# Down weights quantised in the attention stage, router logits in the FFN, last part laid out anew

## What was changed

- The V units stand behind the W units in the attention stage's list (68 units in 17 tiles instead of 44). They aren't transposed there, but stored to `wdq_d` in DRAM, and 24 DMA transposes bring them into `wdT` during the first units of the FFN.
- Casts of later weights to bf16 (GpSimd's queue) start with unit 60, one for each unit, instead of with unit 16, one for every other.
- The router's logits are made per tile in the FFN loop from a transposed row tile `zT`, and the last ones beside the last `down`; `route_masks` and `route_places` move from s = 2 and 3 to s = -1 and 0. Three of eight `wec` are loaded when the last gate/up matmul is done, the token rows lie in `wec` 3 and 4.
- `S0`, the first step with experts, goes from 11 to 9, and `S1`, the first step with gathers, from 34 to 30, one or two tiles in a step.
- `oT` has a place of its own and is loaded slice by slice from s = 29 on, with `wo1_sb` ahead; one slice stays behind the last step. A gather writes straight into `mo`, with four buffers instead of three for the second.

```diff
     units = [("W", m, sl) for m in range(2) for sl in range(ICH)]
+    units += [("V", sl, p) for sl in range(KC) for p in range(3)]
     NWA = len(units)
...
-            for _ in range(4):
-                if vs:
-                    units.append(("V",) + vs.pop(0))
...
-    S0 = 11
+    S0 = 9
-    S1 = 34
+    S1 = 30
     def combos_at(s):
-        return [T for T in (2 * (s - S1), 2 * (s - S1) + 1) if 0 <= T < NTM]
+        return [T for T in range(NTM) if S1 + 3 * T // 4 == s]
...  (SyncE: unit_tx)
             elif kind == "V":
-                dst = blocks(wdT[:, :], D)[:, HB[b][0] // 128:HB[b][0] // 128 + n, 128 * a:128 * (a + 1)]
+                e.wait_ge(sm("u_full"), i + 1)
+                e.dma_start(out=wdq_d[128 * a:128 * (a + 1), HB[b][0]:HB[b][0] + HB[b][1]],
+                            in_=ubig[i % R][:, 0:width(i)]).then_inc(sm("u_tx%d" % (i % R)), 16)
+                return
...
+        def z_load(t):
+            e.wait_ge(sm("xn1_st"), 16 * (t + 1))
+            wt(e, "z_mm", t - 1)
+            e.dma_start_transpose(blocks(zT[:, :]), blocks(xn1_d[128 * t:128 * (t + 1), :])).then_inc(sm("zT_tx"), 16)
...
+            if i > NWA:
+                for va, vb in vt[0:5]:
+                    n, o = HB[vb][1] // 128, HB[vb][0]
+                    e.dma_start_transpose(blocks(wdT[:, :], D)[:, o // 128:o // 128 + n, 128 * va:128 * (va + 1)],
+                                          blocks(wdq_d[128 * va:128 * (va + 1), o:o + 128 * n])).then_inc(sm("wd_tx"), 16)
+                vt = vt[5:]
+            if kind == "H" and b == 1 and a >= 5:
+                z_load(a - 4)
...
-        for c in range(KC):
-            e.dma_start(out=wec[c][:, 6 * D:8 * D].rearrange("p (t d) -> p t d", d=D),
-                        in_=xn1_d[WARM + 256 * c:WARM + 256 * (c + 1), :].rearrange("(t p) d -> p t d", p=128)).then_inc(
-                sm("xrow_ld"), 16)
...
+            if s == S1 - 1:
+                e.wait_ge(sm("e_mm"), 2 * NBLK)
+                e.wait_ge(sm("wo_c"), 16 * 4)
+                e.dma_start(out=wo1_sb[:], in_=wo1_d[:]).then_inc(sm("wo1_ld"), 16)
+                for c in range(5):
+                    oT_load(c)
+            if s in (31, 36):
+                oT_load((s - 1) // 5 - 1)
         o_store(NG - 1)
+        oT_load(KC - 1)
...
-        for c in range(KC):
-            e.dma_start(out=oT[:, T_MAIN * c:T_MAIN * (c + 1)], in_=o_d[128 * c:128 * (c + 1), :]).then_inc(sm("oT_ld"), 16)
-        e.dma_start(out=wo1_sb[:], in_=wo1_d[:]).then_inc(sm("wo1_ld"), 16)
...  (GpSimd)
-            if i >= 16 and i % 2 == 0 and done < len(CASTS):
+            if i >= NWA - 8 and done < len(CASTS):
                 cast(done)
...
+        e.wait_ge(sm("gu_mm"), 6 * NT)
+        for c in range(3):
+            wec_load(c)
...
+        for i in range(2):
+            e.wait_ge(sm("scat%d" % i), 16 * 16)
+            wec_load(3 + i)
...
-            e.indirect_dma_start(out=ga[T % 3][:], out_offset=None, in_=ys_d[:, :],
+            for dst, idx in ((mo[:, D * T:D * (T + 1)], idx1), (gb[T % 4][:], idx2)):
+                e.indirect_dma_start(out=dst, out_offset=None, in_=ys_d[:, :],
...  (TensorE)
+        def z_mm(t, out):
+            e.wait_ge(sm("zT_tx"), 16 * t)
+            e.matmul(out, onesr[0:1, :], bgr[0:1, :], start=True, stop=False)
+            for c in range(KC):
+                ins = e.matmul(out, zT[:, 128 * c:128 * (c + 1)], wg1_sb[:, NEXP * c:NEXP * (c + 1)],
+                               start=False, stop=(c == KC - 1))
+            ins.then_inc(sm("z_mm"), 1)
...
+                if j == 1 and t >= 6:
+                    e.wait_ge(sm("z_full"), t - 5)
                 gate_up(t, 2 * j)
                 gate_up(t, 2 * j + 1)
+                if j == 0 and t >= 6:
+                    e.wait_ge(sm("h_silu"), 6 * t)
+                    z_mm(t - 5, pp[4][:, 256:256 + NEXP])
```

More of the change, by code:

```diff
@@ L178, in build_program @@
     xn1T = alloc("D", "xn1T", (128, KC * TP), BF16)
+    wec = [alloc("D", "wec%d" % c, (128, NEXP * D), BF16) for c in range(3)]
     wim = [alloc("D", "wim%d" % i, (128, D), BF16) for i in range(4)]
@@ L213, in build_program @@
     ohm = alloc("D", "ohm", (128, NEXP * 128), BF16)
-    wec = [alloc("D", "wec%d" % c, (128, NEXP * D), BF16) for c in range(KC)]
+    wec += [alloc("D", "wec%d" % c, (128, NEXP * D), BF16) for c in range(3, KC)]
     free_group("D")
-    oT = alloc("F", "oT", (128, KC * TP), BF16)
-    gap1 = alloc("F", "gap1", (128, 4 * D), BF16)
+    x1r = [alloc("F", "x1r%d" % i, (128, D)) for i in range(4)]
+    gap1 = alloc("F", "gap1", (128, KC * TP - 8 * D), BF16)
     wo1_sb = alloc("F", "wo1_sb", (128, KC * D), BF16)
-    gap2 = alloc("F", "gap2", (128, 64 + 1536 + 1024 + 144 + 3 * D + 2 * D + 2 * D), BF16)
+    oT = alloc("F", "oT", (128, KC * T_MAIN), BF16)
+    gap2 = alloc("F", "gap2", (128, 4 * D + 4160 + 4096 + 1536 + 1024 + 144 + 3 * D + 4 * D), BF16)
     mo = alloc("F", "mo", (128, NTM * D))
-    ga = [alloc("F", "ga%d" % i, (128, D)) for i in range(3)]
-    gb = [alloc("F", "gb%d" % i, (128, D)) for i in range(3)]
-    x1r = [alloc("F", "x1r%d" % i, (128, D)) for i in range(3)]
+    gb = [alloc("F", "gb%d" % i, (128, D)) for i in range(4)]
     HB = [(0, 1024), (1024, 1024), (2048, 768)]
@@ L279, in build_program, with o_stored @@
     YB = [0, 4, 6]
-    S0 = 11
+    S0 = 9
     def blocks_at(s):
         return [b for b in (2 * (s - S0), 2 * (s - S0) + 1) if 0 <= b < NBLK]
-    S1 = 34
+    S1 = 30
     def combos_at(s):
-        return [T for T in (2 * (s - S1), 2 * (s - S1) + 1) if 0 <= T < NTM]
-    OST = [16 * ((4 * KC - 1 - i) // 3 + 1) for i in range(3)]
+        return [T for T in range(NTM) if S1 + 3 * T // 4 == s]
+    def o_stored(e, n):
+        for i in range(3):
+            wt(e, "o_st%d" % i, 16 * ((n - 1 - i) // 3 + 1))
     CASTS = [("wifg", i) for i in range(KC)] + [("we", i) for i in range(4 * NEXP)] + [("wo", i) for i in range(4)]
@@ L426, in xs_load @@
             if b == 0:
-                e.wait_ge(sm("scat"), 32 * 16)
+                e.wait_ge(sm("scat0"), 16 * 16)
+                e.wait_ge(sm("scat1"), 16 * 16)
             if b >= 3:
@@ L431, in xs_load @@
                 sm("xsT_ld%d" % (b % 3)), 16)
+        for i in range(NWA - R, NWA):
+            e.wait_ge(sm("u_tx%d" % (i % R)), 16 * (i // R + 1))
         s_load(0)
         s_load(1)
+        vt = [(a, b) for b in range(3) for a in range(KC)]
         for i in range(NWA, NU):
@@ L449, in sp_program @@
             xn1_load(t)
+        z_load(NT - 4)
         x1_store(NT - 3)
@@ L456, in sp_program @@
             xn1_load(t)
+        z_load(NT - 2)
         x1_store(NT - 1)
+        z_load(NT - 1)
         for t in range(13, NT):
@@ L460, in sp_program, with oT_load @@
         e.wait_ge(sm("mwarm_ld"), 16)
-        e.wait_ge(sm("b_free"), 1)
-        for c in range(KC):
-            e.dma_start(out=wec[c][:, 6 * D:8 * D].rearrange("p (t d) -> p t d", d=D),
-                        in_=xn1_d[WARM + 256 * c:WARM + 256 * (c + 1), :].rearrange("(t p) d -> p t d", p=128)).then_inc(
-                sm("xrow_ld"), 16)
+        def oT_load(c):
+            o_stored(e, 4 * (c + 1))
+            e.dma_start(out=oT[:, T_MAIN * c:T_MAIN * (c + 1)], in_=o_d[128 * c:128 * (c + 1), :]).then_inc(sm("oT_ld"), 16)
         for s in range(-3, NG):
@@ L474, in sp_program @@
                     wim_load(q)
-            if nb[1:]:
-                xs_load(nb[1])
+            for b in nb:
+                xs_load(b)
+            if s == S1 - 1:
[6 more added lines that the diff above has]
+                oT_load((s - 1) // 5 - 1)
         o_store(NG - 1)
+        oT_load(KC - 1)
         e.wait_ge(sm("i_mm"), NG)
@@ L480, in sp_program @@
         e.wait_ge(sm("g_mm"), 4 * KC)
-        for i in range(3):
-            e.wait_ge(sm("o_st%d" % i), OST[i])
-        for c in range(KC):
-            e.dma_start(out=oT[:, T_MAIN * c:T_MAIN * (c + 1)], in_=o_d[128 * c:128 * (c + 1), :]).then_inc(sm("oT_ld"), 16)
-        e.wait_ge(sm("h_sq"), 4 * KC)
-        e.wait_ge(sm("hc"), NG)
-        e.wait_ge(sm("wo_c"), 16 * 4)
-        e.dma_start(out=wo1_sb[:], in_=wo1_d[:]).then_inc(sm("wo1_ld"), 16)
-        e.wait_ge(sm("e_mm"), 2 * NBLK)
-        for T in range(NTM):
[L491 to L498, removed]
+        for T in range(NTM):
+            if T >= 4:
+                e.wait_ge(sm("y_full"), T - 3)
+            e.dma_start(out=x1r[T % 4][:], in_=x1_scr[WARM + 128 * T:WARM + 128 * (T + 1), :]).then_inc(
+                sm("xd_ld%d" % (T % 4)), 16)
+            if T >= 4:
+                e.dma_start(out=yout[128 * (T - 4):128 * (T - 3), :],
+                            in_=mo[:, D * (T - 4):D * (T - 3)]).then_inc(sm("y_st"), 16)
+        for T in range(NTM - 4, NTM):
             e.wait_ge(sm("y_full"), T + 1)
@@ L588, in act_program, with z_out @@
         s_out(NT - 1)
+        def z_out(T, n, src):
+            e.wait_ge(sm("z_mm"), T + n)
```

(114 more changed lines are left out.)

33 lines of the change are left out of this document (14 added, 19 removed).

## What the kernel has to compute

```python
x = L0_attn_x                                   # 2 x 8192 x 1024
xn = layernorm(x)
s = low_rank_attention(xn, Wq, bq, Wk, bk, We, Wr, Wc, bc, Wo, bo)
g = silu(fp4_ffn(xn, w_gate, w_up, w_down))     # 1024 -> 2816 -> 1024
x = x + s * g                                   # layer 0
xn = layernorm(x)
s = hgrn(xn, Wi, Wf, Wg, conv_i, conv_f, gnw, Wo)   # convolution, gated scan, rms norm, projection
g = silu(top2_of_8_experts(xn, We, be, Wg, bg))
x = x + s * g                                   # layer 1

def fp4_linear(x, w):      # blocks of 16 along the last dimension, scale = max|.|/6
    return einsum('bsk,nk->bsn', fp4_quant_dequant(x), fp4_quant_dequant(w))
def fp4_ffn(x, w_gate, w_up, w_down):
    return fp4_linear(silu(fp4_linear(x, w_gate)) * fp4_linear(x, w_up), w_down)
```

## Where the time went without the edit

| what | value |
|---|---|
| median of 3 runs | 2005.77 us (2004.86 to 2009.86) |
| profiled execution, its own time | 2008.38 us |
| its span | 2006.8 us (cores 1989.0 to 2006.8) |
| granted TensorE clock, mean | 0.823 on the slowest core |
| busy PE / DVE / ACT / POOL | 1219.6 / 1337.2 / 649.2 / 485.3 us |
| DMA | 299.30 MB, mean 149 GB/s |
| last expert matmul to last recurrence step | about 1815 to 1904 us |
| first final matmul | 1942.14 us |

### Its profile

The page is one execution under the profiler, slowest core; times in us unless marked ns, Lnnn a source line. Parts: engine busy times, 40 slices in busy tenths (PEclk is TensorE's granted clock), DMA queues, the critical chain, the costliest instruction groups (busy, mean ns, idle before and its releaser), DMA issues.

```text
span 2006.8 us, 22074 instructions; the slowest of 8 cores (1989.0 to 2006.8 us)
## 1 busy us (share of the span) xinstructions
PE 1219.6 (61%) x5795; PEld 553.2 (28%) x5795; DVE 1337.2 (67%) x1820; ACT 649.2 (32%) x1041; POOL 485.3 (24%) x344
## 2 busy tenths in 40 slices
PE   0157755764313129688778867954237998996228
PEld 0023322322101004333333333422113443442013
DVE  5799979994599866777677667636328444457723
ACT  1233423332121212333333333334215444445530
POOL 2211212121233223233323323241170000002326
PEclk9977877877757569898889888987668999998559
DMA  9668999995578754444523232279554555443578
GB/s 182 160 131 192 207 209 243 215 201 134 135 140 146 139 104 66 95 106 100 136 78 83 74 106 62 61 188 268 196 208 103 131 135 132 115 143 123 162 272 285
DMA packets 325261, 299.30 MB, mean 149 GB/s; under 512 B 259580, under 2 KB 264076, under 8 KB 323796
## 3 DMA queue, kind: packets, MB, share of 16 engines
q1 hardware_dynamic: 299428, 203.48, 41.8%
q0 software_dynamic: 14480, 73.96, 16.3%
q10 hardware_dynamic: 11232, 20.45, 3.3%
HBM read 193.84 MB, written 99.09 MB: 146 GB/s over the span
## 4 chain that ended last, share of the span: by engine, by line
PE 32%; DVE 25%; issue 16%; DMA 9%; SPq 7%; POOL 4%; ACT 3%; ACTq 1%; another core or an unknown queue 1%; DVEq 1%; POOLq 0%
PE pp L1411 7%; PE pp L1353 5%; DVE ubuf L839 5%; DVE uam L824 5%; PE pp L1299 5%; PE pp L1301 4%; PE pp L1230 4%; PE pp L1443 3%; DMA xnT<-xnbf 3%; PE pp L1316 2%; DVE uam L830 2%; DVE ubig L842 2%; SPq L415 2%; DVE usc L827 2%; POOL s_b L1115 2%
## 5 line engine op out<-in xcount | busy, mean ns | idle before, releaser
L1109 POOL TENSOR_TENSOR ubig<-ubig,usc 128x1024 bf16<-128x1024 bf16 (+1 forms) x136 | 250.9, 1845 | 971.5 <-DVE ubig L842 971.5
L1299 PE MATMUL pp<-wgT,xqT 128*128 128x512 bf16 (+1 forms) x816 | 312.7, 390 | 265.3 <-DVE ubuf L819 240.5
L1301 PE MATMUL pp<-wuT,xqT 128*128 128x512 bf16 (+1 forms) x816 | 310.8, 389 | 0.0
L1353 PE MATMUL pp<-xn1T,wim 128*128 128x512 bf16 (+1 forms) x896 | 206.3, 387 | 155.1 <-ACT slg L695 74.6
L509 ACT ACTIVATE ubig<-ubuf 128x1024 bf16<-128x1024 f32 (+1 forms) x136 | 138.1, 1016 | 363.7 <-DVE ubuf L832 326.5
L1316 PE MATMUL pp<-wdT,hqT 128*128 128x512 bf16 x748 | 172.1, 384 | 56.9 <-DMA wdT<-ubig 35.8
L824 DVE TENSOR_REDUCE uam<-ubuf 128x64 f32<-128x1024 f32 (+1 forms) x136 | 158.7, 1167 | 56.7 <-DMA ubuf<-wg_nat 22.4
L1299 PEld LDWEIGHTS pp<-wgT,xqT 128*128 128x128 bf16 x816 | 85.1, 104 | 370.1 <-issue 298.6
L940 DVE SCALAR_TENSOR_TENSOR ci<-rawi,conv_i_sb,ci 128x512 f32<-128x512 f32 (+1 forms) x120 | 80.5, 671 | 138.7 <-ACT ci L662 125.8
L842 DVE SCALAR_TENSOR_TENSOR ubig<-ubig,ubuf 128x1024 bf16<-128x1024 bf16 (+1 forms) x136 | 160.0, 1176 | 15.2 <-DVE ubuf L839 1.4
L832 DVE TENSOR_TENSOR ubuf<-ubuf,uam 128x1024 f32<-128x1024 f32 (+1 forms) x136 | 160.0, 1177 | 14.5 <-DVE uam L830 0.5
(11 more groups left out here) (183 smaller groups left out, 1825.6 us busy)
## 6 DMA issues: line engine op xcount, KB each, us to landing
ys_d<-ysh ACTq DMA_DIRECT2D x78, 256.0 KB, 3.4
xbuf<-xin SPq DMA_DIRECT2D x34, 512.0 KB, 5.4
weE_d<-WeE POOLq DMA_DIRECT2D x32, 512.0 KB, 6.4
wec<-weE_d POOLq DMA_DIRECT2D x8, 1536.0 KB
ubuf<-wg_nat SPq DMA_DIRECT2D x22, 512.0 KB, 4.0
ubuf<-wu_nat SPq DMA_DIRECT2D x22, 512.0 KB, 5.9
xs_d<-wq_sb SPq DMA_DIRECT2D x13, 768.0 KB, 5.6
s_scr<-s_t SPq DMA_DIRECT2D x17, 512.0 KB, 3.6
```

The source lines that it names most:

```text
L1109: e.tensor_tensor(out=out, in0=out, in1=each16(usc[r], nb), op=ALU.mult).then_inc(sm("u_full"), 1)
L1299: e.matmul(pp[2 * (s % 3)][:, 0:n], lhs, wgT[:, IFF * k + o:IFF * k + o + n], start=(k == 0), stop=(k == KC - 1))
L1301: ins = e.matmul(pp[2 * (s % 3) + 1][:, 0:n], lhs, wuT[:, IFF * k + o:IFF * k + o + n], start=(k == 0), stop=(k == KC - 1))
L1353: ins = e.matmul(pp[bank][:, 0:gn], wim[q % 4][:, 128 * c:128 * (c + 1)], xn1T[:, TP * c + go:TP * c + go + gn], start=(c == 0), stop=(c = ...
```

## Timing with the edit

Change in run time: +4.8%.

The kernel after takes 2110.07 us in the median of its runs, the kernel before 2007.82 us beside it: ratio 1.0478, interval 1.0426 to 1.053. It is slower by about 100 us. Some runs of any kernel here fall into a slower state of the chip; ratios and intervals leave these out, the medians do not. The profiled execution has a span of 2102.9 us on its slowest core; the cores lie between 2043.3 and 2102.9 us, before between 1989.0 and 2006.8.

The account below looks back on a forecast made before the run. A chain of stages with different limits: VectorE nearly full in attention, DMA engines too, and at the FFN start. 2006 + 105 - 155 + 8 - 30 - 30 = 1904, leaned up to 1912 us, range 1868 to 1962.

Parts of the forecast that it names:

- I add 105 us: Attention stage: the 24 down-weight units, 125 us of VectorE work moved there, lengthen it by 105 us.
- The free tenth: Attention stage: VectorE has about a tenth of its time free, a reason to add 105 us instead of 125.
- The later casts relieve attention: Attention stage: VectorE loses time to DMA that later casts relieve, a reason for adding 105 us; no separate size.
- FFN start -155 us: FFN start: two token tiles took 235 us with the units, about 80 without, so 155 us go.
- not 50: Attention and FFN start together: moving the down-weight units nets -50 us.
- Router logits add nine small matmuls per tile ... +8 us: FFN loop, near its limit: nine small logit matmuls more per tile cost 8 us.
- the start: -30 us: Recurrence start: logits and eight row loads leaving it shorten it by 30 us; experts start two steps sooner without stalling.
- "-30 us" at the end: End of kernel: output rows and weights load earlier, one slice of eight left after the last step, saving 30 us.
- stay hidden: Late recurrence steps: gathers start two steps earlier and their time stays hidden; no cost in the sum.
- The strongest way to slower: Attention +150 us, FFN start gives back only 120, late expert weights eat the rest: 2025 us; slower had 0.05.

## Afterwards

### Why the prediction was wrong

The forecast was 1912 us, with 5 chances in 100 for slower; the kernel took 2110 us, 100 us more than before. The main cause is that the router's logits moved into the FFN, where TensorE waits in order for their operand, together with casts (copies of later weights to bf16) that were delayed and crowded. With both put back, the steps' plan that hangs on the logits too, and everything else of the change kept, the kernel took 2024.64 us, 1.0046 of before, against 1.0478 with them. The casts' schedule alone brought it to 2046.8 us and the logits alone to 2054.78. The steps, in the order in which the prediction took them:

- *"I add 105 us" for 24 more weight units in attention: mis-sized.* The work was right: from 100 to 660 us of the new kernel VectorE was busy 470.8 us, and 344.6 us up to the end of the same stage before. The allowance was wrong. The free tenth was there, but the units did not fill it: with the casts' old schedule VectorE was busy 90% of 100 to 457 us with the units in attention and without them. They cost 137 us (first gate/up matmul at 656 us, and at 519 with the units back in the FFN). As an estimate from these rows, 125 us of work at 90% is 139 us.
- *The later casts relieve attention: true of its main part, and more than lost again.* From 100 to 555 us VectorE was busy 422 us, against 410 with the casts on their old schedule. But the new schedule crowds eight casts of 1.5 MB read and 768 KB written into 555 to 656 us, where VectorE then worked 48 of 105 us instead of 62 (medians of the cores), and the rest of the casts into the FFN. In sum it cost 10 us to the first gate/up matmul, 16 in the FFN's start and 25 in its loop; the prediction priced none of these. Putting the casts' schedule back alone gave 2046.8 us.
- *FFN start -155 us: a little too much.* It was -130 us (229 to 99), and -145 with the casts spread. Together the units' move is worth 8 us by the stages (-145 against +137), not 50, and with the units back in the FFN the kernel took 2049.37 us, not told apart from the 2046.8 with them in attention.
- *"Router logits add nine small matmuls per tile ... +8 us": the step that failed worst.* I priced the matmuls, which take 0.31 us for a tile's eight, and not the order. TensorE runs its program in order and now stands before a matmul whose operand is transposed by a request in SyncE's queue behind another unit's; the loop went from 556 us to 603. Four tiles, those beside the last casts, went from 39 to 40 us to 46 to 47, and the last tile from 28.5 to 40.2. With the logits one tile later, and nothing less to do, the loop took 563 us and the kernel 2058.9 us. The crowded casts made the same wait longer: with their old schedule the four tiles took 40 to 41 us, the last one still 40.4 and the loop 578, and with the logits out of the FFN but the casts still crowded the loop took 557.
- *The turn from the FFN to the recurrence was not in the sum.* The last `down` matmuls now come behind two more logit tiles, and the transpose for the second of them stands in SyncE's queue behind five others, whose issue takes up to 10.57 us each while 6 MB of expert weights load. 44 us became 73, and 44 again with the logits out of the FFN.
- *"the start: -30 us": right in size, wrong in its cause.* The way from the last `down` to the first expert went from 179 to 147 us. But all of it is the earlier routing and the experts' earlier start; with the logits and the first expert step put back and the row loads still out of SyncE's queue it was 179 us again. And the turn took 29 of the 32 us away.
- *"-30 us" at the end: the saving came and was spent.* From the last store of output rows to the first final matmul 9 us are left of 38. But the gathers did not "stay hidden": they begin two steps behind the last expert block instead of four, the store that they wait for took 12.59 us and the first of them that is waited for 9.07, and their first step took 21.9 us, before 12.4. And a step that combines gathered rows takes 12 us instead of 8.7, with one tile or with two, because VectorE and ScalarE then take turns; the new plan has ten such steps where there were six, and two more steps lie behind the experts. The stage went from 131 to 139 us. With two gathered tiles in each of eight steps, which also begin two steps later, and the casts' old schedule, it took 127 us, against 141 with that schedule alone, and the kernel 2021.62 us, 1.0021 of before.

The strongest way to slower that was named had a part of it (attention +149 us, FFN start giving back 130 instead of 155), but put it on the units, and not on a new wait in TensorE's program.

What stays open: the experts' stage is 6 to 10 us longer in every variant that keeps the rest of the change, also with the logits back, and no run isolates why. Nor is it shown why the cores spread over 60 us; before they spread over 18 in the profiled execution and over 12 to 48 in others, and with the casts' old schedule over 30. At the end, no run tells the number of steps with gathers from the distance between the last expert block and the first gather.

### What to carry to other kernels

A small job put into another engine's idle time costs what its operand's last transfer costs, if it stands in an in-order program: ask what stands ahead of that transfer in its own queue, how long it lands under the load of that moment, and give it a whole tile of distance. Background copies are cheap while they are spread out (eight large ones took 10 us of VectorE's work between 200 and 340 us), and dear when pushed together; before moving them "later", ask who is there. And when optional work couples two engines at the end of a step, the price is per step, so put more of it into fewer steps, and leave some distance between the last producer and the first step that needs its rows.

### What the runs showed that I had not expected

- A DMA share of 1.01 does not by itself say that transfers hold the stage: at 350 to 400 us VectorE worked 46.4 to 46.6 of 50 us at shares of 0.66 and of 1.01. Between 200 and 340 us, beside the eight large casts, it did lose 10 us.
- A load of 512 KB or less that lands in 3.5 us in the median took 22.74 us beside the casts, and the issue of a transpose 9.62 us instead of 1.26.
- Eight matmuls of a 128x128 tile with 8 columns end 0.31 us after the first begins, while the transpose of their operand took 3.7 us in the median and up to 16.2 us to land.
